# Two attention layers on 16 images: another order of the work behind the attention

### What does this kernel compute?

```python
def layer0(x):                                   # x: [b, 1024 tokens, 256]
    q, k, v = split(layer_norm(x, g1, beta1) @ w_qkv.T)
    attn = softmax(q @ k.T * 32 ** -0.5)         # 8 heads
    y = x + (attn @ v) @ w_proj.T + b_proj
    return y + relu(layer_norm(y, g2, beta2) @ w1.T + b1) @ w2.T + b2

def layer1(x):                                   # x: [b, 256, 1024]
    f, g, h = wf @ x + bf, wg @ x + bg, wh @ x + bh      # 32 channels each
    attn = softmax(f.T @ g, axis=-1)
    return gamma * (wv @ (h @ attn.T) + bv) + x
```

### Which lines change?

It moves work, and adds no product and takes none away. Behind the attention the job `vals1` is no longer computed between `vals0` and `up0_0`: its first tile comes behind layer 1's maxima and its other three behind their transpose, in the PSUM pair of `q1`, and its evacuation on ScalarE behind `k1`'s. The rotation of the pairs shifts by one. The rest of the maxima goes between the up jobs, the projection ahead of `up0_2`, the transpose behind `up0_3`, and the variance of the second norm behind the first instead of the third step of `down0`. f and g are evacuated in two halves, a quarter of layer 1's maxima goes between the halves, and `q1`'s low part is taken between the maxima. The x0 reciprocals move from steps 0 and 1 to steps 1 and 2, and one maximum from step 1 to step 9.

```diff
--- before.py
+++ after.py
@@ -100,9 +100,10 @@
 
 
     NEXT = ("vals0", "vals1", "q1", "k1")
-    LOOP_JOBS = (["vals0", "vals1"] + [f"up0_{j}" for j in range(4)] + ["down0"]
-                 + [f"up1_{j}" for j in range(4)] + ["down1", "f", "g", "q1", "h", "k1"])
+    LOOP_JOBS = (["vals0"] + [f"up0_{j}" for j in range(4)] + ["down0"]
+                 + [f"up1_{j}" for j in range(4)] + ["down1", "f", "g", "q1", "h", "k1", "vals1"])
     PAIR = {name: i % 3 for i, name in enumerate(LOOP_JOBS)}
+    PAIR["vals1"] = PAIR["q1"]
     NJ = len(LOOP_JOBS)
 
 
@@ -112,13 +113,13 @@
 
     HEAD_ORDER = [1, 2, 3, 0]
 
-    SPREAD = {1: (4, 4, 4, 5, 4, 4, 4, 4, 4, 4, 4, 5, 5, 5, 4, 0), 0: (0, 0, 4, 5, 5, 6, 5, 5, 4, 3, 4, 4, 3, 4, 3, 3)}
+    SPREAD = {1: (4, 3, 4, 5, 4, 4, 4, 4, 4, 5, 4, 5, 5, 5, 4, 0), 0: (0, 0, 4, 5, 5, 6, 5, 5, 4, 3, 4, 4, 3, 4, 3, 3)}
     QK0 = [("q0", 0), ("k0", 0), ("q0", 1), ("k0", 1)]
 
 
 
-    PREVIOUS = {0: [("x0 reciprocal", i, 0) for i in range(2)], 1: [("x0 reciprocal", i, 0) for i in range(2, 4)],
-                2: [("x0", n, 0) for n in range(NCH)], 4: [("x0 lo", 0, 0)]}
+    PREVIOUS = {1: [("x0 reciprocal", i, 0) for i in range(3)],
+                2: [("x0 reciprocal", 3, 0)] + [("x0", n, 0) for n in range(NCH)], 4: [("x0 lo", 0, 0)]}
     OUT = [("out", m, n) for m in range(CT) for n in range(NCH)]
     NEXT_NORM = {10: [("lo", 0, 0)], 14: [("lo", 0, 1)]}
     QUOTIENTS = {11: [("quotient", 0, 0, 0)], 12: [("quotient", 0, 0, 1)],
@@ -146,11 +147,13 @@
             segments[STEPS + s] += {11: [("proj", 0, m) for m in range(CT)], 12: [("mean", 1, 0)]}.get(s, [])
             if s == 14:
                 segments[STEPS + s].insert(2, ("var", 1, 0))
-        segments["turn"] = maxima0 + [("turn", 0)] if more else []
+        segments["rest"] = maxima0 if more else []
         segments["proj"] = [("proj", 1, m) for m in range(CT)]
         segments["mean2"] = [("mean", 1, 1)]
+        segments["turn"] = [("turn", 0)] if more else []
         segments["var2"] = [("var", 1, 1)]
-        segments["layer1"] = maxima(2, range(KT))
+        segments["layer1 first"] = [("max", 2, t, 0) for t in range(KT // 2)]
+        segments["layer1"] = [("max", 2, t, 1) for t in range(KT // 2)] + maxima(2, range(KT // 2, KT))
         segments["turn1"] = [("turn", 2)]
         return segments
 
@@ -225,7 +228,7 @@
         den = sq[:, 1, 0:CH]
 
         def guess(g, n):
-            return y[:, 0, 0:CH] if g + n == 0 else sq[:, 0, CH:2 * CH]
+            return {(0, 0): y[:, 0, 0:CH], (1, 1): y[:, 0, CH:2 * CH]}.get((g, n), sq[:, 0, CH:2 * CH])
 
         att_copy, x0_recips = den, quot
         x0 = sq[0:DH, :, CH:2 * CH]
@@ -296,6 +299,7 @@
         y2_ready = sem("y2_ready")
         y2_hi = sem("y2_hi")
         y2_split = sem("y2_split")
+        fg_half = sem("fg_half")
         fg_hi = sem("fg_hi")
         fg_stacked = sem("fg_stacked")
         x0_recip = sem("x0_recip")
@@ -313,7 +317,7 @@
         for i in range(8):
             READ[f"up{i // 4}_{i % 4}"] = (hid_ready, 2 * i + 2, 16)
         READ["q1"], READ["k1"] = (qk1_staged, 1, 2), (qk1_staged, 2, 2)
-        READ["f"], READ["g"], READ["h"] = (fg_stacked, 1, 2), (fg_stacked, 2, 2), (vals1_ready, 1, 1)
+        READ["f"], READ["g"], READ["h"] = (fg_stacked, 3, 4), (fg_stacked, 4, 4), (vals1_ready, 1, 1)
 
         def wait_read(eng, pl, it, name):
 
@@ -565,6 +569,8 @@
                     last = triple(pair(name)[0:m, n, :], w, cols, src, columns(n), range(CT))
                 if n == NCH - 1:
                     last.then_inc(job_ready, 1)
+                elif name in ("f", "g"):
+                    last.then_inc(fg_half, 1)
 
             def keys_first(dst, src, k, w):
 
@@ -576,11 +582,12 @@
                         n_mm += 1
                 return last
 
-            def values(half):
-                for i in range(4):
+            def values(half, tiles=range(4)):
+                for i in tiles:
                     last = keys_first(pair(f"vals{half}")[:, i // 2, (i % 2) * C:(i % 2) * C + C], nrm, 4 * half + i,
                                       wqkv_s[:, :, :, 2 * C:3 * C])
-                last.then_inc(job_ready, 1)
+                if 3 in tiles:
+                    last.then_inc(job_ready, 1)
 
             def ring(pl, it, segment, part=0, parts=1):
 
@@ -678,7 +685,7 @@
             def hidden_down(it, n, beside=lambda: None):
                 name = f"down{n}"
                 for k in range(HT):
-                    if k == 3:
+                    if k == 1:
                         beside()
                     if k % 2 == 0:
                         pe.wait_ge(hid_split, it * 2 * 4 + n * 4 + k // 2 + 1)
@@ -725,21 +732,19 @@
                 pe.wait_ge(exp_done, it * EXPS + L0_EXPS)
                 if pl.more:
                     values(0)
-                    ring(pl, it, "turn", 0, 4)
+                    ring(pl, it, "rest", 0, 3)
                 pe.wait_ge(ring_read, uses_up_to(pl, it, attention_uses[-1]))
-                if pl.more:
-                    values(1)
-                    ring(pl, it, "turn", 1, 4)
-                pe.wait_ge(sums_copied, it * 4 + 4)
                 pe.wait_ge(norm_split[1], it * NCH + 1)
                 up(0, 0)
-                ring(pl, it, "turn", 2, 4)
+                ring(pl, it, "rest", 1, 3)
+                pe.wait_ge(sums_copied, it * 4 + 4)
                 up(0, 1)
-                ring(pl, it, "turn", 3, 4)
+                ring(pl, it, "rest", 2, 3)
+                ring(pl, it, "proj")
                 up(0, 2)
-                ring(pl, it, "proj")
+                ring(pl, it, "mean2")
                 up(0, 3)
-                ring(pl, it, "mean2")
+                ring(pl, it, "turn")
                 wait_pair(pe, pl, it, "down0")
                 hidden_down(it, 0, lambda: ring(pl, it, "var2"))
                 pe.wait_ge(norm_split[1], it * NCH + NCH)
@@ -751,40 +756,54 @@
 
                 wait_pair(pe, pl, it, "f")
                 wait_pair(pe, pl, it, "g")
-                for n in range(NCH):
-                    pe.wait_ge(y2_split, it * NCH + n + 1)
-                    projection("f", wfhg_s, slice(0, 4 * DH), act, [n])
-                    projection("g", wfhg_s, slice(4 * DH, 7 * DH), act, [n])
+                pe.wait_ge(y2_split, it * NCH + 1)
+                projection("f", wfhg_s, slice(0, 4 * DH), act, [0])
+                projection("g", wfhg_s, slice(4 * DH, 7 * DH), act, [0])
+                if pl.more:
+                    wait_pair(pe, pl, it, "q1")
+                    projection("q1", wqkv_s, slice(P, C), nrm, [0])
+                pe.wait_ge(y2_split, it * NCH + NCH)
+                projection("f", wfhg_s, slice(0, 4 * DH), act, [1])
+                pe.wait_ge(fg_stacked, it * 4 + 2)
+                ring(pl, it, "layer1 first", 0, 2)
+                projection("g", wfhg_s, slice(4 * DH, 7 * DH), act, [1])
+
+                def k1_part(part):
+                    n = part // 3
+                    last = triple(pair("k1")[:, n, :], wqkv_s, slice(C + P, 2 * C), nrm, columns(n), range(CT),
+                                  range(part % 3 * 2, part % 3 * 2 + 2))
+                    if part == 5:
+                        last.then_inc(job_ready, 1)
+
+                if pl.more:
+                    projection("q1", wqkv_s, slice(P, C), nrm, [1])
+                ring(pl, it, "layer1 first", 1, 2)
+                pe.wait_ge(h_copied, it + 1)
+                wait_pair(pe, pl, it, "h")
+                for k in range(KT):
+                    last = pe.matmul(pair("h")[:, 0, k * DH:k * DH + DH], h_rows[:, k * P:k * P + P],
+                                     ident[NEG:P, NEG:P], start=True, stop=True)
+                last.then_inc(job_ready, 1)
+                pe.wait_ge(fg_stacked, it * 4 + 4)
+                if pl.more:
+                    wait_pair(pe, pl, it, "k1")
+                for i in range(6):
+                    ring(pl, it, "layer1", i, 6)
                     if pl.more:
-                        if n == 0:
-                            wait_pair(pe, pl, it, "q1")
-                        projection("q1", wqkv_s, slice(P, C), nrm, [n])
-                pe.wait_ge(fg_stacked, it * 2 + 2)
-                for i in range(8):
-                    ring(pl, it, "layer1", i, 8)
-                    if i == 3:
-                        pe.wait_ge(h_copied, it + 1)
-                        wait_pair(pe, pl, it, "h")
-                        for k in range(KT):
-                            last = pe.matmul(pair("h")[:, 0, k * DH:k * DH + DH], h_rows[:, k * P:k * P + P],
-                                             ident[NEG:P, NEG:P], start=True, stop=True)
-                        last.then_inc(job_ready, 1)
-                    if pl.more and i < 7 and i != 3:
-                        if i == 0:
-                            wait_pair(pe, pl, it, "k1")
-                        part = i if i < 3 else i - 1
```

(67 more changed lines are left out.)

### What did one profiled run look like?

How to read it: one execution, slowest core, us unless ns; L and a number is a source line. 1 busy time by engine, 2 the same in 40 slices (tenths; PEclk the granted TensorE clock), 3 DMA queues, 4 the chain that set the end, 5 groups by cost and what they waited for, 6 DMA issues and landing times.

```text
span 4249.5 us, 51218 instructions
## 1 busy us (share of the span) xinstructions
PE 3925.0 (92%) x19892; PEld 2128.6 (50%) x19892; DVE 2500.9 (59%) x3698; ACT 2095.4 (49%) x3345; POOL 413.9 (10%) x330
## 2 busy tenths in 40 slices
PE   4998999999999998999999999999999999999987
PEld 3445464554645445464554645446464554645534
DVE  2764756656566564756656566564756656566534
ACT  1354645545465454545545454454645545455453
POOL 2100101001010100101001010110101001010000
PEclk9799999999999999999999999999999999999998
DMA  2111101111020111101111020111101111020100
GB/s 75 46 31 43 48 21 40 31 48 43 27 63 22 41 31 43 48 21 40 31 43 48 21 60 22 49 31 43 48 21 40 31 43 48 21 51 20 50 1 11
DMA packets 55202, 158.54 MB, mean 37 GB/s; under 512 B 14800, under 2 KB 17584, under 8 KB 54960
## 3 DMA queue, kind: packets, MB, share of 16 engines
q1 hardware_dynamic: 54960, 155.26, 13.8%
HBM read 36.91 MB, written 16.78 MB: 13 GB/s over the span
## 4 chain that ended last, share of the span: by engine, by line
PE 77%; DVE 11%; ACT 7%; issue 2%; DMA 1%; POOL 1%; SPq 0%; ACTq 0%; POOLq 0%; DVEq 0%
PE lin L665 12%; PE lin L557 12%; PE lin L668 10%; PE lin L643 10%; PE maxp L607 10%; DVE mx L1133 5%; PE lin L687 4%; PE lin L607 4%; PE lin L794 3%; PE maxp L557 3%; PE lin L651 2%; PE lin L574 2%; ACT pr L883 2%; PE maxp L619 1%; ACT pr L970 1%
## 5 line engine op out<-in xcount | busy, mean ns | idle before, releaser
L883 ACT ACTIVATE pr<-lin 128x512 f32<-128x512 f32 x2048 | 1077.8, 601 | 820.2 <-PE lin L643 817.8
L1133 DVE TENSOR_REDUCE mx<-maxp 128x1 f32<-128x512 f32 x1671 | 1095.3, 682 | 549.1 <-PE maxp L607 546.1
L643 PE MATMUL lin<-qs,ks 97*128 97x512 f32 x2048 | 776.9, 426 | 64.2 <-ACT pr L883 59.0
L607 PE MATMUL maxp<-ks,qs 96*128 96x512 f32 x1671 | 737.0, 460 | 52.2 <-DVE mx L1133 22.4
L1133 DVE TENSOR_REDUCE mx<-lin 128x1 f32<-128x512 f32 x633 | 431.5, 682 | 269.4 <-PE lin L607 267.0
L665 PE MATMUL lin<-pr,vals 128*32 128x512 f32 x4096 | 558.5, 618 | 0.0
L668 PE MATMUL lin<-pr,ones 128*32 128x512 f32 x4096 | 545.3, 605 | 0.0
L643 PEld LDWEIGHTS lin<-qs,ks 97*128 97x128 f32 x2048 | 382.3, 190 | 322.6 <-ACT pr L883 206.4
L607 PEld LDWEIGHTS maxp<-ks,qs 96*128 96x128 f32 x1671 | 322.4, 197 | 420.4 <-DVE mx L1133 316.9
L557 PE MATMUL lin<-act,w_s 128*128 128x512 f32 x1536 | 375.0, 398 | 19.1 <-DVE act L1205 19.1
L557 PEld LDWEIGHTS lin<-act,w_s 128*128 128x128 f32 x1536 | 288.7, 190 | 92.2 <-DVE act L1205 22.7
(11 more groups left out here) (145 smaller groups left out, 4000.3 us busy)
## 6 DMA issues: line engine op xcount, KB each, us to landing
qs<-xc SPq DMA_DIRECT2D x192, 128.0 KB, 2.4
ks<-y SPq DMA_DIRECT2D x192, 128.0 KB, 2.4
qs<-act SPq DMA_DIRECT2D x192, 128.0 KB, 2.3
ks<-act SPq DMA_DIRECT2D x192, 128.0 KB, 2.4
xc<-in_x SPq DMA_DIRECT2D x16, 1024.0 KB, 4.9
xin<-in_x SPq DMA_DIRECT2D x16, 1024.0 KB, 7.0
out_y<-y SPq DMA_DIRECT2D x32, 512.0 KB, 2.7
xc<-in_w SPq DMA_DIRECT2D x2, 512.0 KB, 4.6
```

The costliest lines, as they stand in the source:

```text
L607: last = pe.matmul(bank, q[:, t * P:t * P + P], k[:, columns(n)], start=True, stop=True)
L643: pe.matmul(score_banks[unit % 3], ks[0:NEG + 1, h, kt * P:kt * P + P], qs[0:NEG + 1, h, columns(n)], start=True, stop=True).then_inc(scor ...
L883: nc.scalar.activation(probabilities(unit), score_banks[unit % 3], ACT.Exp, scale=SCALE).then_inc(exp_done, 1)
L1133: V.tensor_reduce(mx[:, n, item:item + 1], bank, AX.X, ALU.max).then_inc(ring_read, 1)
```

### How fast was the old version?

| | |
|---|---|
| time, median of 3 | 4249.07 us (4248.11 to 4251.34) |
| profiled execution | 4251.28 us, its span 4249.5 us |
| TensorE (PE) busy | 3925.0 us, 92% |
| TensorE weight load (PEld) busy | 2128.6 us, 50% |
| VectorE (DVE) busy | 2500.9 us, 59% |
| ScalarE (ACT) busy | 2095.4 us, 49% |
| GpSimd (POOL) busy | 413.9 us, 10% |
| chain that ended last | PE 77%, DVE 11%, ACT 7%, issue 2% |
| mean granted TensorE clock | 0.957 |

### Faster or slower?

Faster: a run takes 4.3% less time than it did.

The kernel after takes 4067.86 us (median of 4 runs, 4061.78 to 4072.74) against 4249.27 us before: a ratio of 0.9572, interval 0.9557 to 0.9587. The profiled execution has a span of 4059.8 us against 4249.5 us; it is the fastest of the four after, so that stages read from it make the gain a little larger (189.7 us) than the medians do (181 us). TensorE is busy 3845.4 us of it (95%), the mean granted TensorE clock is 0.978 instead of 0.957.

A forecast was written before the change was run, and what follows sets the result against it. TensorE, with one fixed order of matmuls, was taken as the bound. Terms sum to -8.85 us per image, -133 us for 15 images and about -5 for the last: 4111 us; 5 us for the clock gives 4106, between 4050 and 4165.

The forecast's parts named there:

- the likeliest case: Whole kernel: 4106 us, with only 5 us in all taken for a clock that comes back.
- The values' second half: Straight behind the attention: 2.9 us per image saved, as these matmuls go where TensorE is idle before the layer 1 scores.
- the new wait: Ahead of the first up projection: it comes 2.9 us sooner and finds its split input not yet there, +0.7 us.
- The four waits between the up and down jobs: Waits for transpose, mean, variance and second norm's split: work put ahead of each brings back nearly all of 4.25 us.
- Layer 1's maxima in two parts: Layer 1: four of sixteen maxima run while TensorE still projects; less q1's remainder and some fit, -3.2 us per image.
- some fit: Layer 1's maxima: an adjustment without a size of its own, named beside q1's remainder within the -3.2 us.
- The copy ahead of the first exponentials: ScalarE, layer 1: the values' copy stands ahead of the first exponentials, +0.8 us per image.
- The clock, the mis-sized term: Behind the idle stretch: a denser stretch may keep 2.4 GHz, -3.4 us per image, 51 us in all; one chance in three.
- the later x0 reciprocals: Moving the x0 reciprocals later brings at most some tenths of a us per image.
- The feared way to a slower kernel: Layer 1: values wait for q1's remainder; they, copy and scores run serially at low clock, +10 us per image, 4265 us.

### Why was the prediction right, and where its sum was not?

The kernel became 181 us faster (4249.27 to 4067.86 us, 4.3%) where 143 us were forecast. Direction and range held; the likeliest case was 38 us too slow. The main cause of the gain is that TensorE's idle time behind the attention was filled with work that stood elsewhere in its order. Of the 12.4 us per image, about 8.3 us are the idle time itself, and 3.1 us are the clock, which comes back to 2.4 GHz in layer 1's scores when the idle stretch ahead of them is filled. Another 1.0 us is fewer stretches at 1.2 GHz in the attention, whose cause stays open. The forecast had the first part nearly right (8.85 us), put the second at a third of a us, and had nothing for the last.

**The values' second half.** The forecast took off the 2.9 us of these 24 matmuls, added 0.7 us for a wait that they had hidden, and found room for them in the 3.5 us in which TensorE was idle behind layer 1's maxima. The stage from the last attention product to the first up job went from 7.03 to 4.02 us, so the whole 3.0 us came off and the new wait didn't appear. With the values put back there and the idle stretch filled with matmuls of no use, the kernel took 4108.86 us, 41 us more than after, and that stage 6.79 us: 15 x 2.8 = 42 us are the value of the move without its effect on the clock.

**The four waits between the up and down jobs.** The forecast counted 4.25 us back, with a job put ahead of each wait. That is so for three; ahead of the fourth, the split of the second norm (0.98 us), nothing new stands. It went because the variance comes sooner, 18.8 us behind the first up job instead of 23.6 us. The stage from the first up job to the second chunk's shrank by 3.28 us (32.67 to 29.39 us); 0.40 us of the mean's wait is left and 0.55 us came new ahead of the projection. With the old order put back alone, the waits returned as 1.12, 0.86, 1.27 and 0.98 us. Together with the values, this is 6.3 us against 6.45 in the sum: two errors that nearly cancel.

**Layer 1's maxima in two parts.** -3.2 us were forecast for running four of the sixteen maxima sooner, -1.7 us measured (23.39 to 21.66 us from f to the transpose). The sum didn't carry its own figure: four maxima of 0.64 us less 1.2 us for `q1`'s remainder are 1.4 us, and the other 1.8 us, "some fit", had no row behind them. In the trace the maxima begin 4.1 us sooner and take 2.2 us longer from the first to the last, as `q1`'s remainder (1.28 us) and the second halves of f and g (1.49 us) now stand among them, with 0.6 us less idle time. With f and g evacuated whole and everything else as after, the stage took 25.98 us, so with `q1`'s remainder among the maxima the split is worth 4.3 us. A part of that is the clock: the stage then had 6.8 us at 1.2 GHz instead of 3.2 us, and the transposes of h took 3.32 us instead of 1.97 us. The tile of values costs nothing here: the transpose starts 0.15 us behind the last operation of the maxima, before 0.14 us.

**The copy ahead of the first exponentials.** +0.8 us were forecast. With filling matmuls in place of the values, and so without their copy there, layer 1's scores took 13.95 us, and 14.02 us after: the price is 0.1 us.

**The clock, the mis-sized term.** The forecast saw that TensorE ran the layer 1 scores at 1.2 GHz behind an idle stretch and priced the return to 2.4 GHz well, at 3.4 us per image if it came wholly, but gave it one chance in three and took 5 us in all for it. The stage of layer 1's scores fell from 17.14 to 14.02 us on average, with no low stretch in any of 14 images, 3.1 x 15 = 47 us. That it is the filling that does it is shown by one run: the kernel before, with 24 matmuls per image that compute nothing of use put in the idle stretch, and nothing moved, took 4198.4 us, 51 us less for more work. In it those scores take 13.95 us, and the granted clock behind the first of them is 1.00 where it was 0.50. Three other kernels with the values or the filling there have no low stretch in these scores either, in 42 images; the one with the reciprocals put back has one of 3.4 us in one of 14. The Trainium skill puts it so, in "TensorE: Matmul & The Clock Gate", section "What's actually happening": "the default state is throttled, and activity releases the throttle." The trace agrees: the same products ran at 0.50 behind 6.33 us of work in 9.8 us, and at 1.00 behind 8.88 us (filled) and 9.23 us (after).

**The clock inside the attention, not in the sum at all.** The forecast put the later x0 reciprocals at some tenths of a us per image. Their own worth is 0.2 us (149.14 against 148.9 us for an attention without low clock). But with them and one maximum put back alone the kernel took 4094.52 us, 27 us more: 12 of 14 attentions then had two stretches of 3.4 us at 1.2 GHz. The first begins 5.4 to 6.4 us in, a place where no kernel with the later reciprocals has one (0 of 70 attentions). The kernel before has the reciprocals in the same steps and only the stretch at 117 us, so their place says where the first low stretch can fall and not whether it does. The attention of every kernel measured fits one reading: 148.8 to 149.1 us, plus 1.2 to 1.7 us for each low stretch. Before, every image had one; after, six of fourteen had one. At 1.6 us each this gives 0.9 us per image, and with the 0.2 us nearly the 1.15 us of the stage.

**The parts don't add up.** Put back one at a time, the four parts cost 88, 98, 70 and 27 us, 283 us together, where all four are worth 181. The stages tell what the surplus is made of. By the profiled executions it is 9 us per image, by the medians 6.8 us. More than half of it, 4.7 us, lies in the attention. It was 0.7 to 2.1 us longer with each part put back, 5.8 us together, and is only 1.15 us shorter in the whole change. With the old order put back it had 4.9 us at 1.2 GHz instead of 1.5 us, with the same instructions. Some 3.3 us lie between f and the transpose, where f and g evacuated whole cost 4.3 us against 1.7 us in the whole change, and where the time at 1.2 GHz rose from 3.2 to 6.3 us with the old order and to 6.8 us with f and g whole. Another 1.5 us lie ahead of the first up job, where the old order brings waits that the kernel before doesn't have. In the kernel before, whose loop repeats every 256.0 us, 13 of 14 images have the same low stretches at the same places; in the kernels with another period they come and go from image to image. The Trainium skill says in "TensorE: Matmul & The Clock Gate", section "What's actually happening", that the hardware's measure of activity is "free-running" and doesn't restart with the kernel. That fits what the traces show, that the same idle time of 1.6 us, 115 us into the attention, is followed by a low stretch in some images and not in others. That the period alone decides it wasn't tried.

**The feared way to a slower kernel**, values, copy and scores one after another behind q1's remainder, was put at 4265 us (its 10 us per image on top of 4111 us are 4261 us). It didn't show: between transpose and first score there are 2.56 us, where there were 2.60 us before, and the values' tiles fill them.

### What carries over to other kernels?

Read the granted clock of the stage behind each stretch in which TensorE is less busy, and price a change that fills the stretch twice: once for the work that moves there, and once for what runs behind it. Whether the second price is real can be tried before anything is moved, by putting matmuls of no use in the gap; here that alone gave 1.2%. Where single parts of a change are taken back to price them, read the stages and the low stretches, not the total, since a shift of some us elsewhere moved the total by as much as the part.

### What did the runs show of the hardware?

- The clock fell though TensorE was never idle for long at once. In the kernel before, the longest wait ahead of the slow scores is 2.29 us, in a stretch of 9.8 us with 6.33 us of work. It begins at 2185.5 us, and the clock falls before it ends: two windows of 1 us show 1.00 before it and 0.50 inside it. The wait ahead of it, for the transpose, is 1.08 us. The rows are length, PE, PEld, DVE, ACT, POOL, PEclk, DMA, GB/s:

```profile
2184.00:2185.00 1.00, 0.16 (x1) 0.00 (x0) 0.97 (x3) 0.31 (x1) 0.00 (x0) 1.00 0.00 0
2186.00:2187.00 1.00, 0.00 (x0) 0.00 (x0) 1.00 (x2) 0.00 (x0) 0.00 (x0) 0.50 0.00 0
```

- Low stretches are 3.4 us long or a few times that (10.2 us around the layer 1 scores before). One of 3.4 us costs the attention 1.2 to 1.7 us; TensorE is busy 144.3 us of its 149.0 us.
- Before, the loop repeated every 255.9 to 256.4 us, 256.0 us on average (not about 257 us), and 13 of 14 images had the same low stretches. After, the periods lie between 242.7 and 245.1 us, by the low stretches in the image, and single executions differ by more (4061.78 to 4072.74 us) than before (4248.11 to 4251.34 us).
